# Scores of the first attention: row groups of 32 in place of a padded query

## The edit

The query tile has 128 columns instead of 512 and is written by one copy over all 128 partitions instead of four over 32; it is no longer cleared. Each score product takes only its own 32 rows of query and key, and the two products of a step take two neighbouring groups of 32 rows. In the order of TensorE the scores stand behind slot 2 instead of ahead of it, right ahead of the value product; slot 2 holds the transpose of the next sequence's normalised input in every first step (g = 0) and nothing in the second.

```diff
-    q_t = [sb(f"q_t{i}", [128, 4 * S if layer == 0 else 8 * S]) for i in range(2)]
+    q_t = [sb(f"q_t{i}", [128, S if layer == 0 else 8 * S]) for i in range(2)]
...
             for r in range(2):
-                j = 2 * g + r
-                last = nc.tensor.matmul(score[:, r, 0:SL * C], q_t[par][:, j * S:(j + 1) * S], k_t[par][:, :], start=True, stop=True)
+                rows = slice(32 * (2 * g + r), 32 * (2 * g + r) + 32)
+                last = nc.tensor.matmul(score[:, r, 0:SL * C], q_t[par][rows, :], k_t[par][rows, :], start=True, stop=True)
...
         in_slot(b, g, 1, project)
-        if layer != 1 and b < NB:
+        if layer == 3 and b < NB:
             scores(pe, b, g, i)
         in_slot(b, g, 2, project)
+        if layer == 0 and b < NB:
+            scores(pe, b, g, i)
         if i >= 2:
             value_product(pe, b, g, i)
...
         elif name == "q" and layer == 0:
-            if b < 2:
-                act.wait_ge(zeroed, 4)
-            for j in range(4):
-                rows = slice(32 * j, 32 * j + 32)
-                last = nc.scalar.activation(q_t[par][rows, j * S:(j + 1) * S], bank[rows, 0:S], ACT.Identity, bias=w[rows, 384:385])
-                if j < 3:
-                    last.then_inc(q_part, 1)
+            last = nc.scalar.activation(q_t[par][:, :], bank[:, 0:S], ACT.Identity, bias=w[:, 384:385])
...
             if b < 2:
-                dve.wait_ge(zeroed, 4)
+                dve.wait_ge(zeroed, 2)
...
             for i in range(2):
-                nc.gpsimd.memset(q_t[i][:, :], 0.0).then_inc(zeroed, 1)
                 nc.gpsimd.memset(v[i][:, :], 0.0).then_inc(zeroed, 1)
```

More of the change, by code:

```diff
@@ L165, in attention @@
     if layer != 3:
-        zeroed, q_part = sem("zeroed"), sem("q_part")
+        zeroed = sem("zeroed")
     if layer == 0:
@@ L171, in attention @@
     if layer == 1:
-        k_part = sem("k_part")
+        q_part, k_part = sem("q_part"), sem("k_part")
         bias_in, bias_sum, bias_out = sem("bias_in"), sem("bias_sum"), sem("bias_out")
```

## The computation

```python
x = x + _L0_xattn_ref(_layernorm(x, axis=-1), ctx_1024, Wq, bq, Wk, bk, Wv, bv)   # x (64, 128, 128), ctx (64, 77, 128)

def _L0_xattn_ref(q, v, Wq, bq, Wk, bk, Wv, bv):
    H, d = 16, 8
    qp, kp, vp = q @ Wq + bq, v @ Wk + bk, v @ Wv + bv
    qh, kh, vh = (t.reshape(b, -1, H, d) for t in (qp, kp, vp))
    scores = jnp.einsum('bhqd,bkhd->bhqk', qh, kh) / np.sqrt(EMBED_DIM)
    att = jax.nn.softmax(scores, axis=-1)
    out = jnp.einsum('bhqk,bkhd->bqhd', att, vh)
    return out.reshape(b, sq, EMBED_DIM)
```

## Baseline

| what | us |
|---|---|
| time, median of 3 runs | 817.57 (817.08 to 818.54) |
| profiled execution, slowest core | 815.7 (cores 807.3 to 815.7) |
| TensorE busy | 739.7 (91%) |
| VectorE busy | 533.4 (65%) |
| ScalarE busy | 363.9 (45%) |
| GpSimd busy | 131.8 (16%) |

### Profiler output for the unedited kernel

The page is one execution under the profiler, slowest core; times in us unless marked ns, Lnnn a source line. Parts: engine busy times, 40 slices in busy tenths (PEclk is TensorE's granted clock), DMA queues, the critical chain, the costliest instruction groups (busy, mean ns, idle before and its releaser), DMA issues.

```text
span 815.7 us, 18272 instructions; the slowest of 8 cores (807.3 to 815.7 us)
## 1 busy us (share of the span) xinstructions
PE 739.7 (91%) x5769; PEld 610.3 (75%) x5769; DVE 533.4 (65%) x1404; ACT 363.9 (45%) x759; POOL 131.8 (16%) x216
## 2 busy tenths in 40 slices
PE   4998999989999899999999996988999999987675
PEld 2776899878887799997888874875677777766443
DVE  2897467698888476663434335745877777686674
ACT  2676333265656322224343433435666565653111
POOL 3210242200000122210000015620000000002330
PEclk9999899999999999999999998999999999996655
DMA  7930000000000110000000000000000000000000
GB/s 193 328 116 2 2 1 2 2 1 2 1 2 1 51 55 1 3 1 2 2 1 2 1 2 0 2 0 2 2 1 2 1 2 1 2 1 1 0 14 13
DMA packets 4228, 16.69 MB, mean 20 GB/s; under 512 B 540, under 2 KB 3165, under 8 KB 3370
## 3 DMA queue, kind: packets, MB, share of 16 engines
q1 hardware_dynamic: 3994, 15.46, 6.1%
q10 hardware_dynamic: 144, 0.08, 0.0%
HBM read 15.01 MB, written 0.52 MB: 19 GB/s over the span
## 4 chain that ended last, share of the span: by engine, by line
PE 79%; issue 7%; DVE 7%; ACT 4%; POOL 2%; DMA 0%; DVEq 0%; ACTq 0%; POOLq 0%
PE banks L1036 10%; PE banks L1048 7%; PE banks L292 6%; PE banks L214 4%; PE banks L232 4%; PE banks L714 4%; PE banks L757 3%; PE banks L218 3%; PE banks L270 3%; PE banks L221 3%; PE banks L319 2%; PE banks L315 2%; PE banks L734 2%; PE banks L1621 2%; PE banks L698 2%
## 5 line engine op out<-in xcount | busy, mean ns | idle before, releaser
L1036 PE MATMUL banks<-part_xn_t,w 128*128 128x128 f32 x768 | 103.7, 279 | 0.3 <-DVE part_h L1135 0.3
L64 POOL TENSOR_SCALAR rstd<-moments 128x1 f32<-128x1 f32 x72 | 14.3, 198 | 541.5 <-DVE moments L58 541.1
L1036 PEld LDWEIGHTS banks<-part_xn_t,w 128*128 128x128 f32 x768 | 95.1, 195 | 1.4 <-issue 1.4
L292 PE MATMUL banks<-constants,part_probs 128*77 128x128 f32 (+1 forms) x512 | 74.3, 283 | 2.1 <-DVE part_probs L509 1.9
L1048 PE MATMUL banks<-w,part_h 128*128 128x128 f32 x512 | 75.3, 280 | 0.1
L501 DVE TENSOR_REDUCE part_total<-part_probs 128x8 f32<-128x616 f32 (+1 forms) x64 | 57.2, 894 | 23.6 <-ACT part_probs L436 22.8
L292 PEld LDWEIGHTS banks<-constants,part_probs 128*77 128x77 f32 (+1 forms) x512 | 61.6, 152 | 12.7 <-issue 11.9
L1048 PEld LDWEIGHTS banks<-w,part_h 128*128 128x128 f32 x512 | 64.8, 192 | 2.0 <-issue 1.4
L436 ACT ACTIVATE part_probs<-part_probs 128x616 f32<-128x616 f32 (+1 forms) x64 | 51.2, 800 | 30.3 <-DVE part_probs L589 29.9
L927 POOL TENSOR_TENSOR r_ex<-constants,r_shifted 128x8 f32<-128x8 f32 (+1 forms) x24 | 50.0, 2081 | 80.8 <-DVE r_shifted L923 80.8
L1148 DVE SCALAR_TENSOR_TENSOR x_all<-banks,part_gates,x_all 128x128 f32<-128x128 f32 x128 | 44.4, 347 | 25.2 <-PE banks L1048 20.8
(11 more groups left out here) (224 smaller groups left out, 1519.2 us busy)
## 6 DMA issues: line engine op xcount, KB each, us to landing
w<-in_w SPq DMA_DIRECT2D x1, 3076.0 KB, 24.8
w<-in_w SPq DMA_DIRECT2D x1, 2064.0 KB, 13.6
w<-in_w SPq DMA_DIRECT2D x1, 2060.0 KB, 16.0
w<-in_w SPq DMA_DIRECT2D x1, 2049.5 KB, 30.4
w<-in_w SPq DMA_DIRECT2D x1, 2049.0 KB, 8.5
w<-in_w SPq DMA_DIRECT2D x1, 1160.0 KB, 32.3
x_all<-in_x SPq DMA_DIRECT2D x4, 128.0 KB, 8.6
out_x<-x_all SPq DMA_DIRECT2D x4, 128.0 KB, 1.8
```

The lines of the kernel that those rows point to most:

```text
L292: last = nc.tensor.transpose(pt[part][0:height, j * 128:(j + 1) * 128], p[:, r, keys], k.ident)
L1036: last = nc.tensor.matmul(up[n % UPS][:, j * 128:(j + 1) * 128], w_in[:, col:col + 128], xn_t[b % 2][:, :], start=True, stop=True)
```

## A guess before measuring

VectorE was taken to set the pace in the first attention's steady part, TensorE close behind, with the main gain at the start. Terms 1.05 + 1.1 + 2.4 + 0.7 = 5.2 us off; forecast 812.6 us, range 810.0 to 816.0.

## Measured

New time over old: 1.0057, so slower.

The change takes 821.76 us (median of 7), the kernel before 817.3 us beside it (median of 4; 818.54 us over all 7); the ratio is 1.0057, with a 95% interval of 1.0036 to 1.0078. So it is slower, by some 4.7 us. In some executions of the kernel before and of the experiments, part of the cores ran later stages at a lower clock; they are left out of all ratios, and the experiments that were hit most are read by their traces up to the end of the second layer, where no core shows it yet.

What follows compares the result with a forecast made beforehand.

Steps and rivals of the forecast that it cites:

- 0.1 us gained in each pair of the steady part: First attention, steady part: halved scores free TensorE but barely shorten a pair; 0.1 us each, some 0.7 us over seven pairs.
- 1.05 us for the clears: Start of the first attention: two GpSimd clears of the query tile (0.53 and 0.52 us) go, so the first normalisation starts earlier.
- 1.1 us for the copies: Start of the first attention: one query copy of about 0.36 us replaces four taking 1.51 us that hold the first scores.
- 2.4 us for the first two scores: First two steps of the first attention: two row groups run side by side, halving 2.39 us of scores twice.
- Later stages simply start earlier: After the first attention: the summed gain of 5.2 us carries through, as later stages only start earlier.
- the 5.2 us of the sum: Whole kernel: 1.05 for clears, 1.1 for copies, 2.4 for first scores and 0.7 for the steady pairs.
- The slower way that the prediction named: Idler TensorE gets the lower clock for a stretch; one pair gives back about 7 us, near 819.7 us; slower 0.07.
- The second named outcome, row groups that don't overlap: Score products: if 32-row groups don't run side by side, only about 2.2 us remain of the gain (815.4 us).

## Review

### Why the prediction was wrong

**The main cause is the order of TensorE's queue.** The change moved the scores behind the transpose of the next normalised input. That transpose needs the PSUM bank from which VectorE still has to scale the last output, so once a pair of steps the scores waited for VectorE, and VectorE, which sets the pace of this stage, waited for the scores. With the change kept and the scores put ahead of that transpose again the kernel took 817.16 us, 0.9994 of the kernel before (0.9980 to 1.0009), against 1.0057 (1.0036 to 1.0078) for the whole change; with the transpose alone moved behind the value product 0.9997 (0.9968 to 1.0027); and the order alone, put into the kernel before, made that some 10 us slower (827.39 and 828.28 against 818.32 and 817.59 us).

**The step that failed: 0.1 us gained in each pair of the steady part.** The prediction said that VectorE sets the pace there, so shorter scores gain little. That was right: with the scores ahead a pair gained 0.14 us (7.60 to 7.46, mean of the cores), though TensorE had about 0.5 us less to do in it. But it priced only the length of the scores and gave the new place in the order no term. In the change a pair at the higher clock took 8.32 us on a core where the same pair took 7.71 us before: 0.61 us lost instead of 0.1 gained, with waits of up to 1.0 us of VectorE for the scores. Over seven pairs that is about 4 us (7 x 0.61), an estimate from this one core.

**The start: right in kind, smaller in size.** The prediction took 1.05 us for the clears, 1.1 us for the copies and 2.4 us for the first two scores, 4.55 us before the steady part. With the scores ahead the second maximum of the scores came 3.5 us earlier (16.7 for 20.2 us). Clears and copies alone, with scores on all 128 rows, brought the end of the second layer from 157.8 to 155.7 us in one execution: 2.1 us, about their two terms. The scores were over-sized: the two products on 32 rows took 1.40 us in place of 2.39, so 1.0 us less each time and not 1.2. Most of the other 0.6 us is a wait that the prediction had no term for: VectorE adds a bias to the value projection ahead of the first maximum, and the DMA of that bias had not landed. Core 2 with the scores ahead, whose first scores ended at 12.93 us:

```profile
13.66 0.28 DVE L452 TENSOR_TENSOR part_v<-banks,bias_rows 77x128 f32<-77x128 f32 x1 [4.30 <-DMA bias_rows<-in_L_xattn_bout]
13.87 0.79 DVE L577 TENSOR_REDUCE part_peak<-banks 128x8 f32<-128x616 f32 x1
```

The first maximum started 0.1 us behind the end of the first scores on every core before, and with the scores ahead 0.6 us behind it on the mean of the cores, up to 1.25. The clears were to give 1.05 us, and TensorE's first transpose came 0.9 us earlier (7.7 for 8.6 us, mean of the cores); on three cores, where it had been one, it waited for a DMA of the context. The Trainium skill (TensorE: Matmul & The Clock Gate, Why this matters for your kernels) says that a single product on 32 rows takes as long as one on 128 and that the gain lies in row groups running side by side. The trace agrees nearly: one instruction of the scores took 0.78 us on 32 rows and 0.72 on 128 at the lower rate, and two groups gave a factor of 1.7 (2.39 over 1.40), or 1.5 at the higher clock (1.20 over 0.79).

**"Later stages simply start earlier" failed too.** With the scores ahead the lead of 3.5 us had shrunk to 1.4 us at the fifth value product; it was 1.9 us at the fourteenth (one group of value products a step), and 0.5 us at the end of the second layer. The first loss goes with the rate of TensorE at the start: with 32 rows the first value products took 1.92 us on five of eight cores, where with full rows in the same order they took 1.07 us on all. The second goes with the rate at the end of the stage: the last but one group of value products took 1.4 to 1.9 us, where it had taken 1.07 us on seven of eight cores before. So even without the order's cost, the 5.2 us of the sum came to nothing that the interval shows. (The sum itself ends at 812.4 us, 817.57 less 5.2, and not at the 812.6 us that was forecast; the difference bears on nothing.)

**The slower way that the prediction named did come, but together with the order and smaller.** It feared a stretch at the lower clock because TensorE has less to do, at 7 us a pair. In the change the granted clock fell to 0.50 again in mid-stage on most cores; a pair at the lower rate took 11.2 us on core 0 against 8.3 at the higher, so 2.8 us more, not 7, since that pair is not all TensorE. Less work for TensorE did not bring it by itself: with 32 rows and the scores ahead, or with only the transpose moved, no core showed a clock under 1.00 between 30 and 70 us. With full rows and the scores behind the transpose, where TensorE has all its work, all eight cores fell to 0.50 from 23 to 25 us until 30 to 32, behind a wait of TensorE of 1.6 to 2.2 us; after 35 us, with waits of up to 1.2 us, they fell no more. So the falls came with the order; that in the change they came again after 35 us, with 32 rows, stays unexplained. The second named outcome, row groups that don't overlap, did not come.

How the 4.7 us split in a middling execution between the wait and the fallen clock stays open: the profiled execution was the longest, and its cores reach the fourteenth value product between 3.6 and 11.8 us late. In it, on the mean of the cores, 5.1 of the 8.9 us lost between the first and the fourteenth value product were lost before the fifth (20.4 us for 15.3; with the scores ahead 17.4).

### What to carry to other kernels

When an instruction moves in an in-order queue, price what it now stands behind, not only what it costs: follow each wait of those instructions, the reuse of a PSUM bank as well as the data, back to the engine that sets the pace. Here the loop from that engine through another and back cost 0.6 us on a pair of 7.7 us, and the lower clock came with it. And a saving at the start of a stage is worth what is left of it at the end of the next one; look for it there before it is added to a sum.

### What the runs showed of the hardware that was not expected

The higher rate of TensorE came at other times for other products. In the same order, full-row scores had the first value product at 1.07 us on all eight cores; scores on 32 rows had it at 1.92 us on five and six of eight in two runs, and on all eight with the transpose moved behind the value product; and scores on 32 rows issued twice, with TensorE busy 10.00 of 10.00 us, kept 1.92 us until about 70 us on two cores, while two others were at 1.07 us by 22 us. Why products on fewer rows bring it later stays open. Full rows alone did not settle it either: behind the waiting transpose the rate had come on all eight cores and was lost again, after TensorE had stood 1.6 to 2.2 us, and the first value product took 1.85 to 1.92 us.

The granted clock in the windows reads 1.00 from the start of the span until its first change, also while value products take 1.92 us, as they do where it reads 0.50. In the first stretch of a program the durations of a known instruction tell the rate; that column does not.

A gap that looks like a mark of the change is none. The weight loads of the value products stand without work right behind the 32-row scores, here in the change on core 2:

```profile
32.19 0.80 PEld L315 LDWEIGHTS banks<-part_probs_t,part_v 77*32 77x32 f32 x16 [0.42 <-issue]
```

On the same core of the kernel before they do so for as long behind scores on all 128 rows:

```profile
27.82 0.80 PEld L315 LDWEIGHTS banks<-part_probs_t,part_v 77*32 77x32 f32 x16 [0.42 <-issue]
```

So the 0.42 us cannot be put down to the row groups. The Trainium skill (TensorEngine Tiling (Array Packing), Tiling Modes, Key Properties) says that a change of tiling mode drains the engine. The value products stand on 32 columns in every kernel here, behind products of another shape, so no run shows whether such a drain is part of the gap.
